# Differential attention with a gated feed forward: DMA transposes that move two tiles or two heads at once, and the feed forward's products one step earlier

### What is the reference?

```python
def ref(x):                                    # x: (8, 512, 512)
    xn = layernorm(x)
    qkv = xn @ Wqkv.T + bqkv                   # 4096 wide: 16 q, 8 k, 8 v of 128
    q = q.reshape(B, S, 8, 2, 128)
    k = repeat(k.reshape(B, S, 4, 2, 128), 2, axis=2)
    v = repeat(v.reshape(B, S, 4, 256), 2, axis=2)
    p1 = softmax(causal(q[..., 0, :] @ k[..., 0, :].T / sqrt(128)))
    p2 = softmax(causal(q[..., 1, :] @ k[..., 1, :].T / sqrt(128)))
    o = (p1 - lam * p2) @ v                    # 256 wide for each head
    o = o * rsqrt(mean(o * o) + 1e-5) * subln_w * (1 - LAMBDA_INIT)
    s = o.reshape(B, S, 2048) @ out_w.T + out_b
    g = silu(mxfp4(xn) @ mxfp4(ffn_w).T + ffn_b)   # mxfp4: quantise and dequantise in blocks of 32
    return x + s * g
```

### What does the change do?

Each xT transpose now takes two tiles of rows, and so does each aq transpose. The head outputs are transposed two heads at once, in even steps only; for that the heads of a group come in the order 0, 1, 1, 0, ..., and `on` has three slots of which two neighbours hold a pair. The xT layout goes tile by tile. The feed-forward products move from steps 22 to 25 to steps 21 to 24. Some small tiles are packed together to make room. Lines of the diff that only move small tiles or rename them are cut.

```diff
 X_STEP = 5
-FFN_STEP = 22
+FFN_AT = (21, 22, 23, 24)
 QUANT_AT = {(s + ds, slot): [(k + a, op) for a, op in ops] for s, k in ((1, 0), (3, 2)) for ds, slot, ops in (
...
     for k in range(NT):
-        steps[FFN_STEP + k].append(("ffn", 0, k))
+        steps[FFN_AT[k]].append(("ffn", 0, k))
     return steps
 
 
 PROLOGUE = [(kind, 0, j) for kind, j in PROJ]
 X_SPLIT = {14: 0, 16: 1, 18: 2, 19: 3}
-X_TURN = {21: (0, 1), 22: (2, 3)}
+X_TURN = {21: 0, 22: 1}
 
...
 
+def head(r):
+
+    return (r + r // 2) % 2
+
+
+def on_slot(n):
+
+    return (0, 1, 2, 1)[n % 4]
+
+
 def fill_of(kind, b, g, j):
...
         pT = sb("pT", [P, AHEAD, 2 * NT, P], F16)
-        on = sb("on", [P, 2, 2, 2, P], F16)
+        on = sb("on", [P, 3, 2, 2, P], F16)
         v32 = sb("v32", [P, 2, E], F32)
...
 
-            def transpose_x(n):
-
-                k = n % NT
-                sp.wait_ge(xh_lo, n + 1)
-                sp.dma_start_transpose(xT[:, :, :, k * P:(k + 1) * P].rearrange("p s a t -> p (s a) t"),
-                                       xh[k].rearrange("p s h -> p (s h)")).then_inc(xT_done[k], 16)
-
-            for k in range(NT):
-                transpose_x(k)
+            def transpose_x(n, j):
+
+                sp.wait_ge(xh_lo, n + 2 * j + 2)
+                sp.dma_start_transpose(xT[:, 2 * j:2 * j + 2].rearrange("p k s a t -> p (k s a) t"),
+                                       gate[:, 2 * j:2 * j + 2, :].bitcast(F16).rearrange("p k n -> p (k n)"))\
+                  .then_inc(xT_done[j], 16)
+
+            for j in range(2):
+                transpose_x(0, j)
             for n in range(4, 16):
                 load_w(n)
-            for k in range(NT):
-                sp.wait_ge(xT_done[k], 16)
+            for j in range(2):
+                sp.wait_ge(xT_done[j], 16)
             sp.dma_start(gate[:], fw_d.rearrange("(k p) h -> p k h", p=P)).then_inc(ld_fw, 16)
...
             def transpose_o(n):
+
                 b, g, r, _ = place(n)
-                i, h = r // 2, r % 2
-                wait(sp, on_lo, n + 1)
+                i, first = r // 2, min(on_slot(n - 1), on_slot(n))
+                sp.wait_ge(on_lo, n + 1)
                 if b and g == 0:
 
                     sp.wait_ge(fill_done, fill_of("out", b, 0, i) + 1)
-                c = 4 * g + 2 * h
-                sp.dma_start_transpose(oT[:, c:c + 2, :, i * P:(i + 1) * P].rearrange("p c s t -> p (c s) t"),
-                                       on[:, h].rearrange("p c s t -> p (c s t)")).then_inc(oT_done[h], 16)
+                c = 4 * g
+                sp.dma_start_transpose(oT[:, c:c + 4, :, i * P:(i + 1) * P].rearrange("p c s t -> p (c s) t"),
+                                       on[:, first:first + 2].rearrange("p h c s t -> p (h c s t)"))\
+                  .then_inc(oT_done[n // 2 % 2], 16)
 
...
                       .then_inc(wT_done, 16)
-                for k in X_TURN.get(s, ()) if b + 1 < B else ():
-
-                    sp.wait_ge(fill_done, fill_of("v", b, G - 1, k // 2) + 1)
-                    transpose_x((b + 1) * NT + k)
+                if s in X_TURN and b + 1 < B:
+
+                    sp.wait_ge(fill_done, fill_of("v", b, G - 1, X_TURN[s]) + 1)
+                    transpose_x((b + 1) * NT, X_TURN[s])
                 if s == 0 and b:
                     residual(b - 1, 0)
                 if b and s in (3, 5, 7, 9):
                     store(b - 1, (s - 3) // 2)
                     if s < 9:
                         residual(b - 1, (s - 1) // 2)
-                if b == B - 1 and s == FFN_STEP + 3:
+                if b == B - 1 and s == FFN_AT[NT - 1]:
                     sp.wait_ge(fill_done, fill_of("ffn", b, 0, 1) + 1)
                     residual(b, 0)
-                for k in {10: (0, 1), 11: (2, 3)}.get(s, ()):
-
-                    if k == 0:
+                if s in (10, 11):
+                    j = s - 10
+                    if j == 0:
                         sp.wait_ge(q_done, (b + 1) * NT + (NT if b else 0))
-                    if k == 2:
+                    else:
                         sp.wait_ge(res_free, 16 + 16 * b * NT)
-                    sp.dma_start_transpose(aqT[k], aq[:, k, :]).then_inc(aT_done[k], 16)
-                if b and s < STEPS and s % 2:
-                    continue
-                if b and 0 < s <= STEPS:
-                    transpose_o(n - 2)
-                if n:
+                    sp.dma_start_transpose((xres, res)[j][:].bitcast(BF16).rearrange("p (c t) -> p c t", t=P),
+                                           aq[:, 2 * j:2 * j + 2, :].rearrange("p k h -> p (k h)")).then_inc(aT_done[j], 16)
+                if n and n % 2 == 0:
                     transpose_o(n - 1)
...
                     ch = slice(c * P, (c + 1) * P)
-                    last = split3(bank, [((wqkv[:, 0, a, ch], wqkv[:, 1, a, ch]), (xT[:, 0, a, :], xT[:, 1, a, :]))
+                    last = split3(bank, [((wqkv[:, 0, a, ch], wqkv[:, 1, a, ch]), (xT[:, :, 0, a, :], xT[:, :, 1, a, :]))
                                          for a in range(NC)])
                 elif kind == "v":
                     c = chunk_of(kind, g, 0)
                     ch = slice(c * P, (c + 2) * P)
                     for half in range(2):
-                        tok = slice((2 * j + half) * P, (2 * j + half + 1) * P)
+                        k = 2 * j + half
                         last = split3(bank[:, half * E:(half + 1) * E],
-                                      [((xT[:, 0, a, tok], xT[:, 1, a, tok]), (wqkv[:, 0, a, ch], wqkv[:, 1, a, ch]))
+                                      [((xT[:, k, 0, a, :], xT[:, k, 1, a, :]), (wqkv[:, 0, a, ch], wqkv[:, 1, a, ch]))
                                        for a in range(NC)])
...
                     first, end = LAST_PIECES[j][g] if kind == "last" else (0, OC)
-                    heads_in = f.out // NT * (G * NT) + j + 1
+                    pair = f.out // NT * (G * NT) + j
                     if first < OC - 4:
-                        for h in range(2):
-                            pe.wait_ge(oT_done[h], 16 * (heads_in + (G - 2) * NT))
+                        pe.wait_ge(oT_done[j % 2], 16 * ((pair + (G - 2) * NT) // 2 + 1))
                         last = split3(bank, pairs[first:min(end, OC - 4)], start=first == 0, stop=False)
                     if end == OC:
-                        for h in range(2):
-                            pe.wait_ge(oT_done[h], 16 * (heads_in + (G - 1) * NT))
+                        pe.wait_ge(oT_done[j % 2], 16 * ((pair + (G - 1) * NT) // 2 + 1))
                         last = split3(bank, pairs[OC - 4:], start=False)
                 last.then_inc(fill_done, 1)
 
             def scores(n):
                 b, g, r, w = place(n)
-                i, h = r // 2, r % 2
+                i, h = r // 2, head(r)
                 if r < 2 and n >= 2:
...
                     if n == 0:
-                        for k in range(NT):
-                            pe.wait_ge(xT_done[k], 16)
+                        for j in range(2):
+                            pe.wait_ge(xT_done[j], 16)
                         pe.wait_ge(su_free, 8)
...
 
-                        for k in range(NT):
-                            pe.wait_ge(xT_done[k], 16 * (b + 2))
+                        for j in range(2):
+                            pe.wait_ge(xT_done[j], 16 * (b + 2))
                     elif f.kind == "ffn":
                         pe.wait_ge(wT_done, 16 * NT)
-                        pe.wait_ge(aT_done[f.j], 16 * (b + 1))
+                        pe.wait_ge(aT_done[f.j // 2], 16 * (b + 1))
                     fill(f)
...
                     if f.gate // NT + 1 < B:
-                        act.wait_ge(xT_done[j], 16 * (f.gate // NT + 2))
+                        act.wait_ge(xT_done[j // 2], 16 * (f.gate // NT + 2))
                     run(gate[:, j, :], bank, ACT.Tanh, scale=0.5).then_inc(tanh_done, 1)
...
             def normalised(n):
-                h = n % 2
                 act.wait_ge(norm_done, n + 1)
 
-                wait(act, oT_done[h], 16 * (n // 2))
-                run(on[:, h, :, 0, :], o_ps[h].rearrange("p (c t) -> p c t", c=2), ACT.Copy,
+                used = n // 2 - (1 if n % 2 else 2)
+                if used >= 0:
+                    act.wait_ge(oT_done[used % 2], 16 * (used // 2 + 1))
+                run(on[:, on_slot(n), :, 0, :], o_ps[n % 2].rearrange("p (c t) -> p c t", c=2), ACT.Copy,
                     scale=norm[:, n % 6, 1:2]).then_inc(on_hi, 1)
...
                 dve.wait_ge(scores_done, n + 1)
-                c = 4 * g + 2 * (r % 2) + m
+                c = 4 * g + 2 * head(r) + m
                 sc = sc_ps[u][:, m, 0:w]
...
                 dve.wait_ge(on_hi, n + 1)
-                stt(out=on[:, h, :, 1, :], in0=o_ps[h].rearrange("p (c t) -> p c t", c=2),
-                    scalar=norm[:, n % 6, 1:2], in1=on[:, h, :, 0, :], op0=ALU.mult, op1=ALU.subtract)\
```

(37 more changed lines are left out.)

### What does the profiler show before the change?

One profiled execution on the slowest core, in us unless ns is written; L12 is line 12 of the kernel. 1 busy time (PEld: TensorE's weight loads), 2 busy tenths in 40 slices (PEclk: granted clock), 3 DMA queues, 4 the chain that ended last, 5 costly groups with the idle time before them and its releaser, 6 DMA issues.

```text
span 1683.6 us, 28249 instructions
## 1 busy us (share of the span) xinstructions
PE 1509.6 (90%) x9137; PEld 891.1 (53%) x9153; DVE 1144.9 (68%) x2697; ACT 885.8 (53%) x2542; POOL 850.2 (50%) x1609
## 2 busy tenths in 40 slices
PE   1656598999989998999989998999989998999978
PEld 1343355555655555555655555545655565545644
DVE  3467777766777577776777577776777567774762
ACT  4563366535663466535663466535664366634651
POOL 2115644555545554555546554555446554464453
PEclk9789799999999999999999999999999999999999
DMA  7401344333342344333342344323352344423332
GB/s 240 160 1 32 66 82 85 63 91 76 67 91 56 87 88 88 64 85 79 64 92 61 84 88 85 70 69 87 67 89 62 88 84 85 76 42 76 76 68 72
DMA packets 389815, 134.29 MB, mean 80 GB/s; under 512 B 366850, under 2 KB 371492, under 8 KB 389668
## 3 DMA queue, kind: packets, MB, share of 16 engines
q1 hardware_dynamic: 389668, 132.48, 37.2%
HBM read 35.41 MB, written 8.39 MB: 26 GB/s over the span
## 4 chain that ended last, share of the span: by engine, by line
PE 65%; DVE 7%; DMA 6%; POOL 5%; ACT 5%; issue 4%; SPq 1%; ACTq 0%; POOLq 0%; DVEq 0%
PE ps L504 18%; PE ps L506 18%; PE ps L505 18%; DMA pT<-ph 4%; PE ps L559 3%; PE ps L561 3%; PE ps L560 3%; ACT pp L695 2%; DVE ps L994 1%; ACT ph L704 1%; DVE ph L1006 1%; PE ps L529 1%; DVE qkv L959 1%; DMA xT<-gate 1%; ACT qkv L672 1%
## 5 line engine op out<-in xcount | busy, mean ns | idle before, releaser
L695 ACT ACTIVATE pp<-ps,ebias 128x384 f32<-128x384 f32 (+3 forms) x512 | 267.9, 523 | 304.2 <-DVE ebias L994 303.9
L1182 POOL TENSOR_TENSOR recip<-psum_l,small 128x1 f32<-128x1 f32 x256 | 140.5, 549 | 436.5 <-ACT pp L695 436.5
L994 DVE CUSTOM_DVE_ANT_0 ps<-ps,mask,ssc 128x384 f32<-128x384 f32 (+3 forms) x512 | 280.8, 553 | 64.8 <-PE ps L561 63.6
L504 PE MATMUL ps<-xT,wqkv 128*128 128x512 f16 x768 | 293.6, 382 | 2.9 <-DMA xT<-gate 2.9
L505 PE MATMUL ps<-xT,wqkv 128*128 128x512 f16 x768 | 293.0, 382 | 0.0
L506 PE MATMUL ps<-xT,wqkv 128*128 128x512 f16 x768 | 293.0, 381 | 0.0
L504 PE MATMUL ps<-qkv,pT 128*128 128x256 f16 x640 | 178.7, 279 | 84.2 <-DMA pT<-ph 64.3
L1006 DVE SCALAR_TENSOR_TENSOR ph<-pp,small,ph 128x128 f16<-128x128 f32 (+3 forms) x256 | 152.7, 597 | 115.1 <-ACT ph L704 112.8
L959 DVE SCALAR_TENSOR_TENSOR qkv<-ps,bsc,qkv 128x512 f16<-128x512 f32 x192 | 143.8, 749 | 105.9 <-ACT qkv L672 104.8
L704 ACT ACTIVATE ph<-pp,small 128x128 f16<-128x128 f32 (+3 forms) x256 | 141.4, 552 | 127.9 <-DVE pp L1000 125.9
L504 PE MATMUL ps<-wout,heads 128*128 128x512 f16 x512 | 194.2, 379 | 0.5 <-DVE small L974 0.5
(11 more groups left out here) (140 smaller groups left out, 2971.5 us busy)
## 6 DMA issues: line engine op xcount, KB each, us to landing
xin<-in_L_attn_hidden_states SPq DMA_DIRECT2D x8, 1024.0 KB, 5.9
xres<-in_L_attn_hidden_states SPq DMA_DIRECT2D x32, 256.0 KB, 2.8
out_x<-res SPq DMA_DIRECT2D x32, 256.0 KB, 2.4
qkv<-in_L_attn_Wqkv_w SPq DMA_DIRECT2D x8, 512.0 KB, 7.4
vbias<-in_L_attn_Wqkv_b SPq DMA_DIRECT2D x32, 128.0 KB, 3.2
heads<-in_L_attn_Wqkv_w SPq DMA_DIRECT2D x8, 512.0 KB, 11.1
pT<-ph SPq DMA_TRANSPOSE x256, 2.8
heads<-on SPq DMA_TRANSPOSE x256, 2.5
```

The source lines that it names most:

```text
L504: mm(out, ah, bh, start=start and j == 0, stop=False)
L695: run(out, sc_ps[u][:, m, 0:w], ACT.Exp, bias=ebias[:, u, m:m + 1], scale=-1.0, accum_out=psum_l[:, n % 6, m:m + 1]).then_inc(exp_done, 1)
L994: nc.vector.tensor_tensor_reduce(sc, sc, mask[:, S - w:S], ssc[:, c:c + 1], BIG, ALU.add, ALU.min, ebias[:, u, m:m + 1]).then_inc(max_done, 1)
```

### How long did it take before?

| what | value |
| --- | --- |
| median of three runs | 1689.07 us (1685.36 to 1690.86) |
| the profiled execution, its time / its span | 1685.42 us / 1683.6 us |
| PE busy | 1509.6 us (90%) |
| DVE busy | 1144.9 us (68%) |
| ACT busy | 885.8 us (53%) |
| POOL busy | 850.2 us (50%) |
| mean granted TensorE clock | 0.975 |
| pT<-ph transposes | x256, 2.8 us from issue to landing |
| heads<-on transposes | x256, 2.5 us |
| xT<-gate transposes | x32, 3.3 us |
| aq transposes (to xres and res) | x16 and x16, 2.5 us |

### Faster or slower?

Slower: a run takes 0.57% more time than it did.

The changed kernel takes 1698.44 us (median of four, 1694.96 to 1700.07) beside 1688.43 us for the kernel before (median of four too); the ratio is 1.0057, with an interval from 1.0034 to 1.0081. The profiled execution took 1694.96 us, its span is 1693.2 us, and the mean granted clock 0.962 instead of 0.975. That mean alone says little: in thirteen further executions of the kernel before it lies between 0.961 and 0.977.

What follows compares the result with a forecast made beforehand. TensorE, busy 90% of the span, was taken to set the pace. 10 us after the aq transposes and 1 us over the turns (2.7 - 1 - 1.5 = 0.2 us each) gave 1689 - 11 = 1678 us, range 1656 to 1699 us.

Steps and rivals of the forecast that it cites:

- The gaps in which TensorE waits for a transposed probability tile are what can be won: TensorE, busy for 90% of the span: the change can win only in its waits for probability tiles, 64.3 us in all.
- One such gap of 3.3 us at the turn and one of 1.7 us behind the aq transposes follow SyncE's back to back issues: Two TensorE gaps, 3.3 us at the turn of xT and 1.7 us after aq, follow SyncE's back to back transposes.
- An issue costs about the same whatever it moves: SyncE's queue: a transpose's issue costs about 1.3 to 1.5 us whatever it moves; each merge should save one.
- 1.2 us of the 1.7 us come back behind the aq transposes in each of 8 batches, 10 us in all: After the aq transposes, merging gives back 1.2 us of a 1.7 us gap in each of 8 batches, 10 us.
- Two xT issues saved gain 2.7 us in a turn, and 1 us is lost to the later landing: Turn of a batch: two saved xT issues are worth up to 2.7 us, less 1 us for the merged xT's landing.
- A merged xT lands about 1 us later: Landing of the xT transpose, 3.32 us when single: the merged one should land an estimated 1 us later.
- ScalarE waits 3 us for the xT transpose, and half of that reaches the chain, 1.5 us a turn: Step 21: the first feed-forward product's tanh waits an estimated 3 us for xT; half, 1.5 us, reaches the chain.
- the way to the other side: The tanh's wait passes whole to later transposes, 7 x 3 = 21 us, giving 1700 us; slower by over 0.3%: 0.20.

### Why was the prediction wrong?

The forecast was 1678 us and faster, with a range from 1656 to 1699 us; measured were 1698.44 us, slower by 0.57%. The main cause of the measured outcome: moving the feed-forward products one step ahead puts a tanh that must wait for the xT transpose just issued into ScalarE's order, ahead of the probabilities of the next step. With ScalarE's tanh alone taken one step later, everything else kept, the kernel took 1670.23 us, ratio 0.9899 instead of 1.0057; with the products back in steps 22 to 25 it took 1671.64 us, ratio 0.9906. The other edits, the merges above all, are a gain of 0.94%; the move of the products turned it into a loss.

Point by point:

- **The gaps in which TensorE waits for a transposed probability tile are what can be won.** Right only in part. With the merges and the products in their old steps, which is 14.3 us faster than before, these waits fell from 64.3 to 56.7 us; TensorE's waits for xT (2.9 us) went too, and those for which the profile names no releaser fell from 7.3 to 1.7 us. In the changed kernel the waits for probability tiles fell further, to 49.9 us, and to 50.3 us with the products alone moved and nothing merged, and both kernels are slower. Their sum doesn't measure the gain.
- **One such gap of 3.3 us at the turn and one of 1.7 us behind the aq transposes follow SyncE's back to back issues.** Misread. These are TensorE's idle times in the kernel before, and SyncE's issues of the tiles that ended the first and the third:

```profile
1037.13 0.28 PE L504 MATMUL ps<-qkv,pT 128*128 128x256 f16 x1 [3.27 <-DMA pT<-ph]
...
1176.98 0.27 PE L504 MATMUL ps<-qkv,pT 128*128 128x256 f16 x1 [1.04 <-issue]
1187.86 0.28 PE L504 MATMUL ps<-qkv,pT 128*128 128x256 f16 x1 [1.71 <-DMA pT<-ph]
```

```profile
1032.23 1.23 SPq L422 DMA_TRANSPOSE pT<-ph  x1
...
1180.48 1.26 SPq L433 DMA_TRANSPOSE heads<-on  x1
1182.59 1.23 SPq L422 DMA_TRANSPOSE pT<-ph  x1
```

The tile that ended the 3.27 us was issued ahead of the xT transposes, which begin at 1033.56 us, so no issue saved among them could bring it forward; with the merges and the products in their old steps the like gap is 3.00 us. The tile that ended the 1.71 us was issued at 1182.59 us, when the queue had been free since 1181.74 us, and took 5.22 us to land. The gap that does stand behind the aq transposes is the one of 1.04 us: the tile issued behind them at 1173.94 us landed at 1176.89 us.
- **An issue costs about the same whatever it moves.** Right for aq, where a merged issue took 1.30 us beside 2.57 us for two. Wrong for xT: a merged issue took 2.0 us at the median, a single one 1.29 us.
- **1.2 us of the 1.7 us come back behind the aq transposes in each of 8 batches, 10 us in all.** Mis-sized. The 1.7 us stood in one batch; in the like place of the others the gap was 0.84 us at most, or missing. The gap right behind the aq transposes was there in all eight batches, 7.3 us together. It is gone in the changed kernel, but in each batch another of 0.3 to 2.0 us stands two or three steps later. The interval behind them, from one head output to the next, shrank by 2.2 us over all eight batches, and all intervals outside the turn together by 7.6 us, several of them without an aq transpose near, such as the seventeenth with 2.2 us.
- **Two xT issues saved gain 2.7 us in a turn, and 1 us is lost to the later landing.** The source was wrong. With the products in their old steps the ratio was 0.9912 with xT single and 0.9906 with xT merged, so the xT merge gains nothing that can be told from zero. Yet the turn, the six intervals of steps 21 to 26, is 7.8 us shorter in both than before, 1.1 us a turn. The merge of the head outputs is the likely source: in the kernel before, a head output's transpose (1.26 us) stands between the xT transposes and the next probability transpose, which is issued 4.08 us behind the first of them (median), and 2.76 us with xT single and the head outputs merged. It isn't shown, as the head outputs' merge wasn't tried alone, and the new layout of xT and the packing of small tiles are in both kernels too.
- **A merged xT lands about 1 us later.** Right: 4.4 us instead of 3.3 us at the median.
- **ScalarE waits 3 us for the xT transpose, and half of that reaches the chain, 1.5 us a turn.** This is the step that failed. The first product's tanh waited 4.0 to 5.2 us at each turn, and as the second merged transpose held up the third product's tanh too, the waits came to 41.6 us in fourteen, 5.9 us a turn. What reached the time is what came back with the products in their old steps, 1.5% or 25 us, 3.6 us a turn. The share, 0.6, is near the half that was assumed; the wait was twice as long. In one turn the path is in the chain that ended last: the xT transpose (5.17 us), the tanh, the probabilities and their transpose (3.31 us) stand behind one another. The next probability transpose was issued 7.17 us behind the first xT transpose at the median (8.02 us in that turn), and with the tanh later 3.71 us.

So a turn was forecast to gain 1.7 us by the merges and to lose 1.5 us by the tanh. It gained 1.1 us and lost 3.6 us; over the launch intervals 21 to 26 lost 17.2 us. The prediction had named this path as the way to the other side: a wait of 3 us that passes whole in seven turns, 21 us, against 10 us gained, which gives 1700 us. The path was the right one; that its number came within 2 us of the measured 1698.44 us is partly luck, as the loss was 25 us and the gain of the merges 15 us.

Two things set that weight. ScalarE takes its instructions in order, so one waiting tanh holds everything behind it: in one turn ScalarE ran nothing for 4.91 us with the next step's probabilities behind the tanh. The Trainium skill, "TensorE: Matmul & The Clock Gate", section "Architectural detail: the array is 16× 32×32, not 1× 128×128", says that the queues of ScalarE and VectorE are strict FIFO; the trace agrees. And the wait hides what the merges had freed: in the same turn SyncE's queue was free from 1038.05 us, but the tile wasn't made until 1043.05 us. The move of the products delayed the next probability transpose by 2.0 us (median) with all transposes single, by 4.2 us with aq and head outputs merged, and by 4.7 us with xT merged as well; it cost 8, 17 and 25 us. The order is the same, and that the one explains the other is argued.

TensorE's clock added to it. Over the steps of the turn the granted clock was 0.84 to 0.90 in seven batches of the changed kernel, and 0.94 to 1.00 both in the kernel before and with the products in their old steps. TensorE was busy 1522.3 us in the changed kernel, 1510.9 us with the products in their old steps and 1511.5 us with the tanh later, for the same matmuls. So about 11 us of the 23 and 25 us between these profiled executions are matmuls that ran longer at the lower level of the clock (1.2 GHz), and the rest is idle time. No run separates the two.

### What carries over to other kernels?

When work moves to an earlier step, list what each of its instructions waits for on every engine it touches, and ask whether that event is issued in the same step: TensorE's share of the move didn't matter here (with the tanh alone placed later the kernel was at 0.9899), the tanh's write into a buffer that a transpose still read did. An instruction that waits for a fresh DMA belongs behind the urgent work of an in-order engine; moving it behind the next step's square, two exponentials and two scaled copies was worth 1.6% here. The Trainium skill, "DMA: Bandwidth & Descriptors", section "Rules for kernel authors", has the rule to issue a DMA early and to wait for it late; the ratios 0.9899 and 1.0057 with the same DMAs agree.

A bundle of edits is judged part by part, and also together: here merges worth -0.94% and a move worth +0.47% by itself came to +0.57%, as the move cost 1.5% once the merges were in.

Before a gap is put down to a queue, find the DMA that ended it and see where it stood in that queue; and before a gap is multiplied by the number of batches, look for it in each of them. Here both readings were wrong, 3.3 us of a gap that the merges couldn't reach and 1.7 us that stood in one batch of eight.

### What did the runs show of the hardware?

The landing of a transpose grew with its size in blocks of 128x128 (two bytes an element): at the median 2.5 us for the four blocks of a single aq or head output, 3.2 to 3.3 us for the eight of a merged one or a single xT, 4.4 us for the sixteen of a merged xT. The time in SyncE's queue was 1.2 to 1.3 us at the median for four or eight blocks alike and 2.0 us for sixteen, so the second eight blocks were not free there as the second four had been.
